# Clearing layer 1's eight tables from SyncE instead of ScalarE, with the wait moved to the first scatter-add

## The chip, the cores and the metric

The kernel runs on one core of one Trainium2 chip. The metric is the device time of one launch in microseconds (us); lower is better. A core has a TensorE (PE), a VectorE (DVE), a ScalarE (ACT), a GpSimd (POOL) and a SyncE (SP), each with its own instruction stream. SP, ACT and POOL can issue DMAs, and all of these run on the same 16 DMA engines.

## The reference

Four graph layers run one after the other on 12,500 nodes of 128 values and 200,000 edges that are sorted by destination. Layer 1, which the change concerns, sums over edges that share a *source*, so its sums go to rows in no order:

```
x = x + L0(relu(layernorm(x)), edge_weight, src, dst)     # messages, segment max over dst, update
x = x + L1(relu(layernorm(x)), ...)                       # below
x = x + L2(relu(layernorm(x)), ...)                       # attention, segment softmax over dst
x = x + L3(relu(layernorm(x)), src, dst)                  # segment sum over dst, linear

L1: xn = batchnorm(x);  mapped = xn @ kernel;  s1, s2 = tanh(sum(xn @ kernel1 * xn)), tanh(sum(xn @ kernel2 * xn))
    e = leaky_relu(s1[src] + s2[dst]);  attn = softmax of e over the edges of one src
    out = segment_sum(attn * mapped[dst], src);  return relu(out)
```

## The kernel before

The program is a row of stages. Each is a block in which every engine has its own stream, and a block ends with all five engines meeting. The stages are `setup_edges`, `setup_nodes`, `load_nodes`, then the stages of layers 0, 1, 2 and 3.

Layer 1 adds its edge rows into eight tables in HBM (`added`, in the code `k.ADD`, 13,440 rows of 130 float32 each). They must be zero before the first row is added. The zeros are written in `setup_nodes`, which comes early: GpSimd sets an SBUF tile `zero` (128 x 1690) to zero, and ScalarE writes it out 9 times for each table, 72 DMAs in all (L351 to L358). Three small writes (`by_rank`, L360) clear the spare rows of three other tables. At the end of its part of the block ScalarE waits until all 75 have landed (L369).

The real work of `setup_nodes` is a search: for each of 104 groups of 128 nodes, where do the node's edges end? It has two levels, and a step b handles one group.

- *tiles* (L395 on VectorE, even groups; L366 on ScalarE, odd groups): compare all 1568 tile heads (`heads`) with the group's node numbers and add up. This gives a row number per node.
- *row* (L403 to L414, VectorE): turns the sum into an index `ends_idx`.
- *gather* (L344, GpSimd): one indirect DMA fetches 128 rows of `dst_float` into `ends_row`.
- *count* (L422, VectorE): counts within the fetched row.

VectorE does these in a fixed order in each step: count of the step three back, then tiles of this step, then row of this step. So the gather of step s has until the beginning of step s+3. There are four slots. ScalarE's loop (52 activations) stands behind the 72 + 3 DMAs in its stream, and VectorE's *row* of group 1 waits for ScalarE's first sum (L402).

After the loop VectorE and TensorE finish the tables `rank_of`, `last_of` and `has_edges`; SyncE, which has waited since it loaded `heads`, stores and reloads `run_ends` (L376 to L379) in the middle of that. Then `load_nodes` begins.

The first scatter-add into the eight tables is L1191 in `layer1_edges`, issued by GpSimd.

Of the kernel before, what the change touches and what calls it, by code (L numbers as in the profile page):

```python
# [26 lines left out]
P = 128  # L27
# [6 lines left out]
ADDERS = SETS * TPG  # L34
W1COLS = P + 2
# [21 lines left out]
def nth4(i, b, less=0):  # L57

    return i * SLOTS + (b + 1 - less)


def after(i, b, d):

    return not isinstance(i, int) or i * SLOTS + b >= d


def uses(i, b, d):

    steps = 1 - (d - b + SLOTS - 1) // SLOTS
    return (b - d) % SLOTS, i if steps == 0 else i + steps  # L70
# [12 lines left out]
def pipelined4(eng, n, lags, deepest, peel_last=False):  # L83


    extra = (deepest + SLOTS - 1) // SLOTS
    end = n - 1 if peel_last else n
    for i in range(min(end, extra + 1)):
        stages(i, n, lags)
    if end > extra + 1:  # L90
        with eng.Fori(extra + 1, end) as i:
            stages(i, n, lags)
    for i in range(end, n + extra):
        stages(i, n, lags)
# [15 lines left out]
class Kit:  # L110
# [37 lines left out]
    def constants(self, ctx):  # L148

        self.ident, self.below, self.ones = (self.sb(ctx, x, [P, P]) for x in ("ident", "below", "ones"))  # L150
        self.above = self.sb(ctx, "above", [P, P])
        self.lane, self.spare = self.sb(ctx, "lane", [P, 1]), self.sb(ctx, "spare", [P, 1])
        self.base_row = self.sb(ctx, "base_row", [1, self.NT], I32)
        self.src_col, self.src_int = self.sb(ctx, "src_col", [P, self.NT]), self.sb(ctx, "src_int", [P, self.NT], I32)
        self.rank_of, self.last_of = (self.sb(ctx, x, [P, self.TN], I32) for x in ("rank_of", "last_of"))
        self.has = self.sb(ctx, "has_edges", [P, self.TN])
        self.settled = ctx.enter_context(self.nc.semaphore("settled"))

    def settle(self, pool):

        pool.sem_inc(self.settled, 1)
# [143 lines left out]
def setup_nodes(k):  # L305
# [3 lines left out]
    s_c1, s_ac1, s_row, s_in, s_id, s_idx, s_c2, s_dve, s_tr, s_st, s_mm, s_cp, s_zero, s_nil = (  # L309
        k.sem("sn_" + x) for x in "headed headed_by_act row in id idx counted dve tr starts mm cp zeroed nil".split())  # L310
    s_got = [k.sem(f"sn_got{b}") for b in range(SLOTS)]
    n = TN // SLOTS
    with ExitStack() as c, nc.Block() as block:
# [4 lines left out]
        c1, c2, rowf, ends = (k.sb(c, f"nd_{n}", [P, TN]) for n in range(4))  # L318
        idx = [k.sb(c, f"ends_idx{b}", [P, 1], I32) for b in range(SLOTS)]
        got = [k.sb(c, f"ends_row{b}", [P, P]) for b in range(SLOTS)]  # L320
        zero = k.sb(c, "zero", [P, 13 * W1COLS])
        junk2 = k.sb(c, "junk2", [P, P])
        endq, startq, flagq, preq, nq, t0, t1, zq = (k.sb(c, f"nq_{n}", [TN, P]) for n in range(8))
        offq = k.sb(c, "offq", [TN, 2])
# [5 lines left out]
        @block.gpsimd  # L330
        def _(pool):
            pool.memset(zero[:], 0.0).then_inc(s_nil, 1)
            pool.iota(nid[:], pattern=[[P, TN]], base=0, channel_multiplier=1,
                      allow_small_or_imprecise_dtypes=True).then_inc(s_id, 1)
            pool.iota(nq[:], pattern=[[1, P]], base=0, channel_multiplier=P,
                      allow_small_or_imprecise_dtypes=True).then_inc(s_id, 1)
            pool.memset(first[:], 0.0).then_inc(s_id, 1)
            pool.memset(zq[:], 0.0).then_inc(s_id, 1)

            with pool.Fori(0, n) as i:  # L340
                for b in range(SLOTS):
                    pool.wait_ge(s_idx, nth4(i, b))
                    k.settle(pool)
                    pool.indirect_dma_start(out=got[b][:], out_offset=None, in_=k.DSTF,  # L344
                                            in_offset=bass.IndirectOffsetOnAxis(ap=idx[b][:], axis=0)
                                            ).then_inc(s_got[b], 16)

        @block.scalar
        def _(act):

            act.wait_ge(s_nil, 1)  # L351
            rows, writes = (k.NP + P) // P, 0
            for t in range(ADDERS):
                flat = k.ADD[t].rearrange("(p a) d -> p (a d)", p=P)
                for r in range(0, rows, 13):
                    w = min(13, rows - r) * W1COLS
                    act.dma_start(flat[:, r * W1COLS:r * W1COLS + w], zero[:, 0:w]).then_inc(s_zero, 16)
                    writes += 1  # L358
            for t in (k.TB0, k.TB1, k.TB2):
                act.dma_start(t[k.NP:, :], zero[:, 0:t.shape[1]]).then_inc(s_zero, 16)  # L360
                writes += 1

            act.wait_ge(s_in, 16)
            act.wait_ge(s_mm, 1)
            with act.Fori(0, TN // 2) as i:
                act.activation(junk_a[:], heads[:], ACT.Sign, bias=nid_half[:, ds(i * 2 + 1, 1)], scale=-1.0,  # L366
                               accum_out=c1[:, ds(i * 2 + 1, 1)]).then_inc(s_ac1, 1)
                act.wait_ge(s_ac1, i + 1)
            act.wait_ge(s_zero, 16 * writes)  # L369

        @block.sync
        def _(sp):
            sp.dma_start(heads[:], k.HEADS.partition_broadcast(P)).then_inc(s_in, 16)
            sp.wait_ge(s_id, 4)
            sp.wait_ge(s_cp, 1)
            sp.dma_start(ENDS[1:].rearrange("(t p) -> t p", p=P), endq[:]).then_inc(s_st, 16)  # L376
            sp.dma_start(ENDS[0:1].unsqueeze(0), first[:]).then_inc(s_st, 16)
            sp.wait_ge(s_st, 32)
            sp.dma_start(startq[:], ENDS[0:k.NP].rearrange("(t p) -> t p", p=P)).then_inc(s_in, 16)  # L379
# [741 lines left out]
def layer1_edges(k):  # L1121
# [11 lines left out]
    with ExitStack() as c, nc.Block() as block:  # L1133
# [25 lines left out]
        @block.sync  # L1159
        def _(sp):  # L1160
            def line_pair(i, b):
                if b % 2:
                    return
                e = ds(i * (SLOTS * G) + b * G, 2 * G)
                if after(i, b, SLOTS):
                    sp.wait_ge(s_dup, nth4(i, b + 1, SLOTS))
                    sp.wait_ge(s_eq, nth4(i, b + 1, SLOTS))
                    k.settle(sp)
                sp.dma_start(rel[b // 2][:], k.REL[e].partition_broadcast(P)).then_inc(ld[b // 2], 16)
                sp.dma_start(lrow[b // 2][:], k.LOW[e].partition_broadcast(P)).then_inc(ld[b // 2], 16)  # L1170
                sp.dma_start(srow[b // 2][:], k.SRCF[e].partition_broadcast(P)).then_inc(ld[b // 2], 16)

            def windows(i, b):
                load_windows(sp, i, b, (0, 1, 2))
            pipelined4(sp, n, ((line_pair, 0), (windows, 0)), DEEPEST)

        @block.gpsimd
        def _(pool):
            pool.iota(iota_t[:], pattern=[[1, TN]], base=0, channel_multiplier=0,
                      allow_small_or_imprecise_dtypes=True).then_inc(s_const, 1)  # L1180

            def add(i, b):
                pool.wait_ge(s_to, nth4(i, b))
                pool.wait_ge(s_py, nth4(i, b))
                k.settle(pool)
                for j in range(TPG):
                    if after(i, b, SETS):
                        slot, times = uses(i, b, SETS)
                        pool.wait_ge(sc[slot][j], times * 16)
                        k.settle(pool)  # L1190
                    pool.indirect_dma_start(out=k.ADD[b % SETS * TPG + j],  # L1191
                                            out_offset=bass.IndirectOffsetOnAxis(ap=to[b][:, j:j + 1], axis=0),
                                            in_=py[b][:, j, :], in_offset=None, compute_op=ALU.add).then_inc(sc[b][j], 16)
            pipelined4(pool, n, ((add, 6),), DEEPEST)
            for b in range(SLOTS):
                for j in range(TPG):
                    pool.wait_ge(sc[b][j], 16 * n)
# [709 lines left out]
def gnn_program(nc, a, out):  # L1907
    with ExitStack() as ctx:
        k = Kit(nc, ctx, a["x"].shape[0], a["src"].shape[0])
        k.constants(ctx)  # L1910
        setup_edges(k, a)
        setup_nodes(k)
        k.X = k.sb(ctx, "X", [P, k.NP])
        k.S1 = k.sb(ctx, "s1_by_node", [P, k.TN])
# [51 lines left out]
```

## Time and profile before

| what | us |
|---|---|
| median of 3 runs | 12405.44 (12399.88 to 12409.87) |
| the profiled execution, its own time | 12413.34 |
| its span (first to last instruction) | 12411.2 |
| `setup_edges` ends, `heads` is loaded | 55.7 |
| the 72 clearing DMAs are issued from ScalarE | 57.2 to 178.9 |
| ScalarE's first activation of the search | 185.8 |
| last count of the search | 397.6 |
| `load_nodes` begins | 408.7 |
| first scatter-add of layer 1 | 3197.2 |

Engines over the whole span: TensorE busy 67%, VectorE 60%, ScalarE 31%, GpSimd 72%. Times in the trace are counted from the beginning of the span. An engine name with a q (ACTq, SPq) is the engine's queue of DMA issues; such a row's duration is how long the issuing took, not the transfer.

### The profile page before, as it was taken

To read this page: it belongs to the slowest core of one execution; us is meant where nothing else is said; L and a number is where in the kernel's file an instruction comes from. 1 tells how busy PE (TensorE), PEld (TensorE's weight loads), DVE (VectorE), ACT (ScalarE), POOL (GpSimd) and SP (SyncE) were. 2 spreads that over 40 slices of the span, in tenths; PEclk is the share of its full clock that TensorE was granted. 3 is DMA by queue.
4 is the path that set the end of the run, shared out by engine and by line. 5 is a ranking of instruction groups with operands and counts; after the bars stand their busy time and mean duration, and the time that the engine had idled before them with its cause. 6 is when DMAs were issued, how large, how long until landed. Compare 5 with 4: busy or idle time off the path is not lost. (4 is left out here: it accounts for less than half of the span.)

```text
span 12411.2 us, 231519 instructions
## 1 busy us (share of the span) xinstructions
PE 8255.1 (67%) x43525; PEld 6069.9 (49%) x43525; DVE 7391.8 (60%) x19758; ACT 3809.7 (31%) x8650; POOL 8932.8 (72%) x7813
## 2 busy tenths in 40 slices
PE   0389999987655555555307999999999933333334
PEld 0256666655555555555305666666666622333333
DVE  3433333344555555555586999999999972222224
ACT  3122222221333333333203555555555501111111
POOL 2377777762688888888607888888888737777776
PEclk9999999995677777777658999999999955555555
DMA  5267777750577777777754666666666514555554
GB/s 226 63 178 207 212 209 208 209 139 19 123 142 140 140 143 142 140 141 143 138 144 137 167 167 167 167 166 167 167 168 167 149 47 125 130 129 129 129 129 124
DMA packets 2399712, 1842.19 MB, mean 148 GB/s; under 512 B 458290, under 2 KB 2102507, under 8 KB 2399068
## 3 DMA queue, kind: packets, MB, share of 16 engines
q1 hardware_dynamic: 1819878, 1246.40, 36.2%
q0 software_dynamic: 399616, 461.34, 20.6%
q10 hardware_dynamic: 180144, 133.66, 3.7%
q8 instruction: 23, 0.38, 0.0%
q14 instruction: 51, 0.42, 0.0%
HBM read 1314.36 MB, written 529.39 MB: 149 GB/s over the span
## 5 line engine op out<-in xcount | busy, mean ns | idle before, releaser
L1191 POOL DMA_INDIRECT added<-e_py,e_to x1568 | 2458.3, 1568 | 497.2 <-issue 381.3
L1501 POOL DMA_INDIRECT e_got<-by_node,e_idx x1568 | 1923.9, 1227 | 446.4 <-issue 374.4
L1812 POOL DMA_INDIRECT e_got<-by_node,e_idx x1568 | 1480.0, 944 | 633.7 <-issue 456.9
L709 POOL DMA_INDIRECT e_got<-by_node,e_idx x1568 | 1493.6, 953 | 489.1 <-issue 425.9
L1331 PE MATMUL e_pY<-e_mx,e_eq 128*128 128x130 f32 x3136 | 655.7, 373 | 1321.7 <-DVE e_mx L1268 1321.1
L1864 PE MATMUL e_pC<-ident,e_got 128*128 128x128 f32 x1568 | 435.6, 433 | 1337.9 <-DMA e_got<-by_node,e_idx 1336.3
L1331 PEld LDWEIGHTS e_pY<-e_mx,e_eq 128*128 128x128 f32 x3136 | 568.2, 271 | 1376.1 <-issue 723.0
L1864 PEld LDWEIGHTS e_pC<-ident,e_got 128*128 128x128 f32 x1568 | 280.5, 217 | 1492.8 <-issue 1294.2
L1832 DVE TENSOR_TENSOR_SCAN e_scan<-e_keep,e_scan,e_pC 128x512 f32<-128x512 bf16 x391 | 500.3, 1280 | 736.3 <-PE e_pT L1872 735.4
L1321 PE MATMUL e_pX<-e_win,e_oh 128*128 128x130 f32 x3136 | 819.9, 353 | 21.2 <-DVE e_low L1215 21.2
L1849 ACT COPY e_row<-e_pT 128x512 f32<-128x512 f32 x392 | 229.8, 586 | 1823.9 <-PE e_pT L1872 1822.5
L1236 DVE TENSOR_TENSOR e_to<-e_away,src_col 128x4 int32<-128x4 f32 x392 | 64.6, 165 | 1148.3 <-DMA added<-e_py,e_to 1144.7
L1322 PE MATMUL e_pX<-s_by_node,e_low 128*128 128x104 f32 x3136 | 716.6, 319 | 0.0
L719 DVE COPY e_idx<-src_int 128x4 int32 (+1 forms) x392 | 73.7, 189 | 1043.2 <-DMA e_got<-by_node,e_idx 1029.5
L1321 PEld LDWEIGHTS e_pX<-e_win,e_oh 128*128 128x128 f32 x3136 | 655.3, 258 | 21.3 <-DVE e_low L1215 21.3
L1678 PE MATMUL e_pM<-e_oh,e_win 128*128 128x128 f32 x3136 | 638.2, 285 | 18.8 <-DVE e_mT L1562 5.9
L1322 PEld LDWEIGHTS e_pX<-s_by_node,e_low 128*128 128x128 f32 x3136 | 640.2, 253 | 0.0
L1678 PEld LDWEIGHTS e_pM<-e_oh,e_win 128*128 128x128 f32 x3136 | 474.9, 191 | 323.9 <-issue 253.8
L1300 ACT ACTIVATE e_ee<-e_l 128x4 f32<-128x4 f32 x392 | 80.5, 205 | 1800.2 <-DVE e_l L1260 1786.9
L735 DVE TENSOR_TENSOR_SCAN e_scan<-e_new,e_scan,e_pB 128x512 f32<-128x512 bf16 x391 | 500.2, 1279 | 185.3 <-PE e_pT L792 87.1
L1679 PE MATMUL e_pM<-ident,e_got 128*128 128x128 f32 x3136 | 607.0, 275 | 0.0
L591 POOL DMA_INDIRECT by_rank<-n_B,n_idx x208 | 199.4, 959 | 548.6 <-DVE n_idx L606 504.3
(266 smaller groups left out, 23848.1 us busy)
## 6 DMA issues: line engine op xcount, KB each, us to landing
edge_rows<-e_row SPq DMA_DIRECT2D x784, 256.0 KB, 2.5
e_rel<-rank_in_window SPq DMA_DIRECT2D x588, 256.0 KB
e_win<-by_rank SPq DMA_DIRECT2D x2352, 64.0 KB
edge_rows<-e_row SPq DMA_DIRECT2D x392, 272.0 KB
e_new<-new_run SPq DMA_DIRECT2D x392, 256.0 KB
e_srow<-src_float SPq DMA_DIRECT2D x196, 512.0 KB
e_ea<-w_padded SPq DMA_DIRECT2D x196, 512.0 KB, 4.3
e_win<-by_rank SPq DMA_DIRECT2D x1176, 65.0 KB
```

The costliest lines, as they stand in the source:

```text
L709: pool.indirect_dma_start(out=got[b][:, j, :], out_offset=None, in_=plain, in_offset=bass.IndirectOffsetOnAxis(ap=idx[b][:, j:j + 1], axis ...
L735: dve.tensor_tensor_scan(out=scan[b % 2][:], data0=new[b // 2][:, (b % 2) * G:(b % 2 + 1) * G], data1=pB[b % 2][:], op0=ALU.add, op1=ALU.m ...
L1191: pool.indirect_dma_start(out=k.ADD[b % SETS * TPG + j], out_offset=bass.IndirectOffsetOnAxis(ap=to[b][:, j:j + 1], axis=0), in_=py[b][:, ...
L1321: pe.matmul(bank[:, j % H, 0:W1COLS], oh[b % 2][:, at], win[b][:, j, :], start=True, stop=True)
L1322: last = pe.matmul(bank[:, j % H, W1COLS:], low[b % 2][:, at], k.S1[:], start=True, stop=True)
L1331: last = pe.matmul(pY[b % 2][j // H][:, j % H, :], eq[b][:, j, :], mx[b % 2][:, j, :], start=True, stop=True)
L1501: pool.indirect_dma_start(out=got[b][:, j, :], out_offset=None, in_=plain, in_offset=bass.IndirectOffsetOnAxis(ap=idx[b][:, j:j + 1], axis ...
L1678: pe.matmul(pM[:, at], win[b][:, j, :], oh[b][:, at], start=True, stop=False)
L1679: pe.matmul(pM[:, at], got[b][:, j, :], k.ident[:], start=False, stop=True)
L1812: pool.indirect_dma_start(out=got[b][:, j, :], out_offset=None, in_=plain, in_offset=bass.IndirectOffsetOnAxis(ap=idx[b][:, j:j + 1], axis ...
L1832: dve.tensor_tensor_scan(out=scan[b][:], data0=keep[b][:], data1=pC[b][:], op0=ALU.mult, op1=ALU.add, initial=0.0 if first else scan[1 - b ...
L1864: last = pe.transpose(pC[b][:, j * P:(j + 1) * P], got[b][:, j, :], k.ident[:])
```

## The change

The tile `zero` becomes a tile that lives for the whole program, and its clearing gets a semaphore of its own, `adders_emptied` (`k.emptied`). The 72 writes are issued by SyncE, right behind its load of `heads`. ScalarE keeps only the three `by_rank` writes. No engine waits for the 72 writes at the end of `setup_nodes`. GpSimd waits for all 72 in `layer1_edges`, ahead of the first scatter-add.

```diff
+        self.zero, self.emptied = self.sb(ctx, "zero", [P, 13 * W1COLS]), ctx.enter_context(self.nc.semaphore("adders_emptied"))
...
         @block.scalar
             act.wait_ge(s_nil, 1)
-            rows, writes = (k.NP + P) // P, 0
-            for t in range(ADDERS):
-                flat = k.ADD[t].rearrange("(p a) d -> p (a d)", p=P)
-                for r in range(0, rows, 13):
-                    w = min(13, rows - r) * W1COLS
-                    act.dma_start(flat[:, r * W1COLS:r * W1COLS + w], zero[:, 0:w]).then_inc(s_zero, 16)
-                    writes += 1
+            writes = 0
             for t in (k.TB0, k.TB1, k.TB2):
                 act.dma_start(t[k.NP:, :], zero[:, 0:t.shape[1]]).then_inc(s_zero, 16)
                 writes += 1
...
         @block.sync
             sp.dma_start(heads[:], k.HEADS.partition_broadcast(P)).then_inc(s_in, 16)
+            sp.wait_ge(s_nil, 1)
+            rows, k.emptyings = (k.NP + P) // P, 0
+            for t in range(ADDERS):
+                flat = k.ADD[t].rearrange("(p a) d -> p (a d)", p=P)
+                for r in range(0, rows, 13):
+                    w = min(13, rows - r) * W1COLS
+                    sp.dma_start(flat[:, r * W1COLS:r * W1COLS + w], zero[:, 0:w]).then_inc(k.emptied, 16)
+                    k.emptyings += 1
             sp.wait_ge(s_id, 4)
             sp.wait_ge(s_cp, 1)
...
         # layer1_edges, gpsimd, behind its iota and ahead of add()
+            pool.wait_ge(k.emptied, 16 * k.emptyings)
```

ScalarE's stream in `setup_nodes` before. The DMA rows are issues; the ACTIVATE is the body of its loop.

```order
L357 DMA added<-zero 128x1690 x8
L357 DMA added<-zero 128x130
L360 DMA by_rank<-zero 128x128
L360 DMA by_rank<-zero 128x130
L360 DMA by_rank<-zero 128x128
L365 UNCONDITIONAL_BRANCH
L365 ISA
L366 ACTIVATE junk_a,nd<-heads,node_id_half 128x1568
```

(The first two rows stand eight times in a row there, once for each table.) The same stream after, from the same place:

```order
L355 DMA by_rank<-zero 128x128
L355 DMA by_rank<-zero 128x130
L355 DMA by_rank<-zero 128x128
L360 UNCONDITIONAL_BRANCH
L360 ISA
L361 ACTIVATE junk_a,nd<-heads,node_id_half 128x1568
```

Nothing but three DMAs is left ahead of the activations. SyncE's stream in `setup_nodes` before:

```order
L371 UNCONDITIONAL_BRANCH
L373 DMA heads<-tile_heads 128x1568
L376 DMA run_ends<-nq 104x128
L377 DMA run_ends<-first_end 1x1
L379 DMA nq<-run_ends 104x128
```

And after, where the two `added` rows again stand eight times:

```order
L366 UNCONDITIONAL_BRANCH
L368 DMA heads<-tile_heads 128x1568
L375 DMA added<-zero 128x1690 x8
L375 DMA added<-zero 128x130
L379 DMA run_ends<-nq 104x128
L380 DMA run_ends<-first_end 1x1
L382 DMA nq<-run_ends 104x128
```

The clearing now stands between the load of `heads` and the three DMAs of `run_ends`. The instructions of VectorE, TensorE and GpSimd keep their order.

## Rows read from the trace of the kernel before

**Rows 1.** Waits, window 55 to 400 us: engine, line, releaser, total, times, longest.

```profile
PE pn_t L457 <- DVE nd L427: 363.0, 1, 363.0
ACT junk_a L366 <- issue: 155.2, 1, 155.2
POOL ends_row L344 <- DVE ends_idx L412: 131.4, 3, 124.2
DVE nd L403 <- ACT junk_a L366: 125.1, 1, 125.1
```

**Rows 2.** Timeline, 55 to 190 us: start, duration, engine, line, operation.

```profile
55.70 0.36 SPq L373 DMA_DIRECT2D heads<-tile_heads  x1
57.24 121.65 ACTq L357 DMA_DIRECT2D added<-zero  x72
60.01 0.22 DVE L386 TENSOR_SCALAR node_id_half<-node_id 128x104 f32<-128x104 f32 x1 [19.59 <-DMA heads<-tile_heads]
...
62.21 0.15 DVE L414 CAST ends_idx<-nd 128x1 int32<-128x1 f32 x1
63.28 1.10 POOL L344 DMA_INDIRECT ends_row<-dst_float,ends_idx  x1 [5.51 <-DVE ends_idx L414]
178.92 6.53 ACTq L360 DMA_DIRECT2D by_rank<-zero  x3
185.76 1.60 ACT L366 ACTIVATE junk_a<-heads,node_id_half 128x1568 f32<-128x1568 f32 x1 [155.24 <-issue]
...
187.67 0.15 DVE L412 TENSOR_SCALAR ends_idx<-nd 128x1 int32<-128x1 f32 x1
...
188.63 0.94 POOL L344 DMA_INDIRECT ends_row<-dst_float,ends_idx  x1 [124.25 <-DVE ends_idx L412]
```

**Rows 3.** Timeline, 192 to 201 us.

```profile
192.00 0.94 POOL L344 DMA_INDIRECT ends_row<-dst_float,ends_idx  x1 [0.30 <-issue]
...
195.47 0.35 DVE L422 TENSOR_SCALAR_CACHE_REDUCE junk<-ends_row,node_id 128x128 f32<-128x128 f32 x1 [4.98 <-DMA ends_row<-dst_float,ends_idx]
...
197.95 0.15 DVE L414 CAST ends_idx<-nd 128x1 int32<-128x1 f32 x1 [0.18 <-DVE nd L406]
198.07 0.35 DVE L422 TENSOR_SCALAR_CACHE_REDUCE junk<-ends_row,node_id 128x128 f32<-128x128 f32 x1
...
198.66 0.15 DVE L412 TENSOR_SCALAR ends_idx<-nd 128x1 int32<-128x1 f32 x1 [0.17 <-DVE nd L403]
198.89 0.94 POOL L344 DMA_INDIRECT ends_row<-dst_float,ends_idx  x1 [5.95 <-DVE ends_idx L412]
198.89 0.35 DVE L422 TENSOR_SCALAR_CACHE_REDUCE junk<-ends_row,node_id 128x128 f32<-128x128 f32 x1
```

**Rows 4.** Tile `ends_row`: whole stage, then the gather of 63.28 alone.

```profile
L344 POOL DMA_INDIRECT ends_row<-dst_float,ends_idx x104: 938/943/1102, 63.3 to 393.6; - x104
DMA to landing us min/median/max: 2.4/2.4/6.9
...
DMA to landing us min/median/max: 6.9/6.9/6.9
```

**Rows 5.** Windows: stretch, its length, busy us of each engine, PEclk, DMA share, GB/s.

```profile
57.00:198.00 141.00, 0.00 (x0) 0.00 (x0) 7.46 (x21) 10.16 (x12) 4.70 (x9) 1.00 1.01 405
190.00:200.00 10.00, 0.00 (x0) 0.00 (x0) 4.52 (x17) 8.40 (x10) 2.83 (x3) 1.00 0.79 299
198.00:298.00 100.00, 0.00 (x0) 0.00 (x0) 76.54 (x258) 77.95 (x92) 48.10 (x51) 1.00 0.10 33
```

**Rows 6.** DMA, window 50 to 320 us: queue totals, issues with time to landing.

```profile
q10 hardware_dynamic: 10800, 56.11, 51.9%
...
added<-zero ACTq DMA_DIRECT2D x64, 845.0 KB, 20.2
```

**Rows 7.** Timeline, 287 to 409 us: the loop's steady part and its end.

```profile
287.15 1.60 ACT L366 ACTIVATE junk_a<-heads,node_id_half 128x1568 f32<-128x1568 f32 x1 [0.37 <-ACT junk_a L366]
289.22 1.60 ACT L366 ACTIVATE junk_a<-heads,node_id_half 128x1568 f32<-128x1568 f32 x1 [0.37 <-ACT junk_a L366]
...
397.60 0.35 DVE L422 TENSOR_SCALAR_CACHE_REDUCE junk<-ends_row,node_id 128x128 f32<-128x128 f32 x1 [1.21 <-DMA ends_row<-dst_float,ends_idx]
...
408.66 19.93 SPq L481 DMA_DIRECT2D X<-in_x_dram  x13
```

**Rows 8.** Waits of SyncE's queue, window 0 to 400 us.

```profile
SPq L375 <- DVEq L432: 343.2, 1, 343.2
```

**Rows 9.** Line L1191, GpSimd's scatter-add: duration ns min/median/max, first and last start.

```profile
L1191 POOL DMA_INDIRECT added<-e_py,e_to x1568: 1541/1542/1810, 3197.2 to 6131.2; - x196
```

**Rows 10.** Windows in layer 0, columns as in rows 5 (the first is PE).

```profile
930.00:1240.00 310.00, 287.34 (x1469) 189.09 (x1469) 115.56 (x184) 72.20 (x122) 235.02 (x247) 0.94 0.76 206
2640.00:2660.00 20.00, 17.70 (x67) 11.75 (x66) 2.65 (x3) 3.53 (x7) 6.57 (x7) 0.66 0.61 111
```

More of the change, by code:

```diff
@@ L320, in setup_nodes @@
         got = [k.sb(c, f"ends_row{b}", [P, P]) for b in range(SLOTS)]
-        zero = k.sb(c, "zero", [P, 13 * W1COLS])
+        zero = k.zero
         junk2 = k.sb(c, "junk2", [P, P])
```

## The prediction

> **What bounds the kernel now.** The stages follow each other and each ends with all engines meeting, so I read the one stage that the change touches, `setup_nodes`, and ask how much earlier it ends. I began with the waits of this stretch: TensorE waits 363.0 us in one piece for VectorE's last work, VectorE waits 125.1 us in one piece for ScalarE's first activation, and ScalarE has 155.2 us of "issue" ahead of that activation [rows 1]. The timeline says what the issue is: 121.65 us for the 72 clearing writes and 6.53 us for the three small ones, 57.24 to 185.45; the first activation starts at 185.76 [rows 2]. The windows say why issuing is slow: from 57 to 198 us the DMA engines are full (share 1.01, 405 GB/s), and a clearing write lands 20.2 us after its issue, so ScalarE is held to the pace of the transfers [rows 5, 6]. VectorE has all it needs for group 0 at 60.01 but is stuck at group 1 until 187.67. So this stretch is a line of three things: clearing (DMA), then the search (VectorE, with a gather in each step), then 11 us of closing work up to 408.66 [rows 7].
>
> **Part 1, the 72 issues leave ScalarE.** ScalarE's first activation can start when `node_id_half` is there: 60.01 + 0.22, about 60.3, instead of 185.76, if the three small issues are through by then. They took 6.53 us behind a full queue [rows 2]; at that price they would be through at 63.8, 3.5 us later. In an empty queue I take them as short, and 0 for them; 3.5 is the bound. VectorE's index of group 1 came 1.91 us behind the start of the activation (187.67 - 185.76) and the gather 0.96 us behind that index [rows 2], so the index comes near 62.4, where VectorE itself is done with group 0 at 62.36. GpSimd's gather of group 0 stands at 63.28, and two gathers in a row start 1.25 us apart (0.94 + 0.30 [rows 3]), so gather 1 starts near 64.5 instead of 188.63: 124.1 us earlier. If nothing else changed, that would be the gain.
>
> **Part 2, the search now runs beside the clearing.** This is the price. A gather landed 6.9 us after its issue at 63.28, while the engines were full, against a median of 2.4 [rows 4]. The same is seen from VectorE: gather 1 was issued at 188.63, inside the full stretch, and VectorE was held until 195.47, 6.84 us; the gather of 192.00 was used at 198.89, 6.89 us [rows 2, 3]. The order count (three back), tiles, row makes a cycle of it. From the start of count s: if step s+3 is odd, count and row end in a new index 0.74 us later (198.07 to 198.66 + 0.15); if even, tiles come in between, 2.63 us (195.47 to 197.95 + 0.15) [rows 3]. From the index GpSimd needs 0.8 us (187.67 + 0.15 to 188.63, and 198.10 to 198.89), then 6.85 us until the data is used. So three steps take 0.8 + 6.85 + 0.74 or + 2.63, in turn; six steps take 18.7 us, 3.11 us a step. Without the load, counts 3 to 103 stand from 198.89 to 397.60, 1.99 us a step [rows 3, 7].
>
> How long does the load last? 56.11 MB went through the clearing queue, from 57.24 to about 198: the share is 1.01 until then, and the window 190 to 200 still has 0.79 [rows 5, 6]. Now gathers ride along. In the unloaded stretch they hold the DMA engines at a share of 0.10 at about 50 gathers in 100 us [rows 5], 0.2 us each; some 43 of them add 8.6 us. So the load ends near 205, and gathers issued by then are used up to 207.
>
> The sum: count 1 starts at 64.5 + 6.85 = 71.4. From there to 207 there are 135.6 / 3.11 = 43.6 steps, so the search stands at count 44.6. The other 58.4 take 58.4 x 1.99 = 116.2 us, and the last count starts at 323.2 instead of 397.60. The stage ends 74.4 us earlier. ScalarE does not hold it: its activations are 2.07 us apart, one for two groups [rows 7], and beside a slower VectorE it only runs ahead.
>
> Here a rule of the Trainium skill bears on the price (DMA: Bandwidth & Descriptors, "Queues, rings and completion order"): each DMA engine goes round the queue rows that have work and drains a packet of typically 9 to 17 descriptors from one before it turns to the next. The row first: 56.11 MB in 10800 packets over 16 engines at 405 GB/s is 0.2 us a packet on average, and a full row of the clearing (1690 x 4 B) takes 0.27 us. By the rule, as an estimate, a gather would wait 9 to 17 such rows, 2.4 to 4.5 us, on top of its 2.4: landing at 4.8 to 6.9. The trace agrees with the upper end (6.9). By the lower end a step would cost 2.4 us, and the gain would be about 100 us; the measured 6.85 decides.
>
> **Part 3, SyncE takes the issues.** Its next DMA in the old order is the store of `run_ends`, and for that its queue had waited 343.2 us [rows 8]. At the same pace, 121.65 us, the issuing ends near 180 to 190. The store is wanted at about 325, so this costs nothing; the cover is some 135 us, and only a search that ended before 205 would use it up. `heads` is issued ahead of the clearing on the same queue, and its landing can't get later than with ScalarE's writes beside it. The three `run_ends` transfers, `load_nodes` and everything behind find an empty DMA system, as before.
>
> **Part 4, the waits.** ScalarE's wait at the end of the stage falls away: before, all had landed at 198, two hundred us ahead of the end, so its removal gives nothing. GpSimd's new wait stands ahead of the first scatter-add, at 3197.2 before [rows 9]; the clearing has then been done for some 2900 us. It stands outside the loop, once. Price 0, even were the clearing ten times slower.
>
> **The time.** The profiled execution took 12413.34, 7.9 above the median of the runs shown. Its own time less 74.4 is 12338.9; for the median of runs I forecast 12405.4 - 74.4 = 12331.
>
> **The rivals.**
> *A, the load costs little.* With the clearing in flight the gathers would be used as fast as unloaded, since the loaded gathers all fell in a moment of a fresh or emptying queue. Then the search runs at 1.99 throughout: about 68 + 102 x 1.99 = 271, gain 127, time 12278. Against it: the three gathers of 63.28, 188.63 and 192.00 lie at both ends of the clearing and say the same.
> *B, the load costs more.* A steady stream of gathers is not three single ones, and they could queue behind each other. With 10 us instead of 6.85 a step costs 4.16 us, gain 51, time 12354. With the 20.2 us of a clearing write [rows 6] it costs 7.6 us, gain 20, time 12386. At worst no gather gets through until the clearing ends, or ScalarE's small writes wait for SyncE's backlog: then the search starts where it starts now, time 12405. For it: nothing in the rows but the 20.2; against it: the gather of 192.00 was issued while the last ones were on their way, and took 6.9 like the first.
> *C, slower.* Layer 0 is bound by TensorE: 287 of 310 us busy at a granted clock of 0.94, and near its end, at 2640, the clock is 0.66 while TensorE is just as busy [rows 10]. So part of the time it is at the lower of its two levels. In this kernel layer 0 would come 74 us sooner behind the idle set-up. If the grant depended on the rest ahead and fell to 0.5 for part of layer 0, a stretch that now takes 310 us would cost some 235 us more (TensorE's 287 us become 540, and the 23 us that it idles take up little), 0.76 us for each us. Some 100 us of that layer at the low level eat the gain, and beyond 130 the kernel is slower by over 0.2%; at 200 us the time is 12331 + 152 = 12483. Against it: TensorE is idle for 400 us ahead of layer 0 before and for 325 after, and the clock read 1.00 through all of it.
>
> **How the numbers follow.** Forecast with its own range 12305 to 12355: 60%. A: 14%. B: 22%, of which half lies under 12380. C: 4%. About 0.2%, 25 us, is what a measurement of this kernel can tell from no change. Faster by more than that: 60 + 14 + 11 and a little of B's edge, 86%; within: 10%; slower: 4%. The range reaches from near A's 12278, which I let stand just outside as its extreme, to the middle of B: 12282 to 12376.
>
> **What would show it.** In the new profile: ScalarE's first activation at 60 to 64; the clearing as one row of SyncE's queue from about 57 to 180 to 190; counts (L422 before) about 3.1 us apart until near 205 and 2.0 behind; gathers landing at 6.9 in the first part; last count near 323; `load_nodes` near 334; from there to the end every stage as long as before. It is wrong if the gathers' landing under load is not 6 to 8 us, if the load ends outside 198 to 215, or if a stage behind `load_nodes` changes its length.

## The result

| | us |
|---|---|
| before, median of 4 runs | 12407.63 (12399.88 to 12409.87) |
| after, median of 4 runs | 12331.92 (12324.33 to 12337.31) |
| ratio after to before | 0.9939, 95% interval 0.9924 to 0.9954 |
| forecast | 12331, range 12282 to 12376 |

The kernel became 76 us faster. The profiled execution of after took 12333.07, its span is 12331.0.

### The profile after

The timeline of after at the beginning of the search, in the columns of [rows 2]. Line numbers have moved: L361 is the old L366, L425 the old L422, L345 the old L344, and L375 is the clearing.

```profile
54.91 0.36 SPq L368 DMA_DIRECT2D heads<-tile_heads  x1
...
56.45 2.30 ACTq L355 DMA_DIRECT2D by_rank<-zero  x3
...
59.26 0.22 DVE L389 TENSOR_SCALAR node_id_half<-node_id 128x104 f32<-128x104 f32 x1 [18.79 <-DMA heads<-tile_heads]
...
59.77 1.60 ACT L361 ACTIVATE junk_a<-heads,node_id_half 128x1568 f32<-128x1568 f32 x1 [29.20 <-DVE node_id_half L389]
...
62.53 1.10 POOL L345 DMA_INDIRECT ends_row<-dst_float,ends_idx  x1 [5.56 <-DVE ends_idx L415]
...
63.94 0.94 POOL L345 DMA_INDIRECT ends_row<-dst_float,ends_idx  x1 [0.30 <-issue]
...
69.89 0.35 DVE L425 TENSOR_SCALAR_CACHE_REDUCE junk<-ends_row,node_id 128x128 f32<-128x128 f32 x1 [5.89 <-DMA ends_row<-dst_float,ends_idx]
...
71.17 0.35 DVE L425 TENSOR_SCALAR_CACHE_REDUCE junk<-ends_row,node_id 128x128 f32<-128x128 f32 x1 [0.67 <-DMA ends_row<-dst_float,ends_idx]
```

ScalarE's three small issues take 2.30 us, and the first activation starts at 59.77, where it stood at 185.76. Gather 1 starts at 63.94 and its count at 71.17 (forecast 64.5 and 71.4). SyncE's queue over the whole stretch:

```profile
56.45 129.75 SPq L375 DMA_DIRECT2D added<-zero  x72
326.70 0.33 SPq L379 DMA_DIRECT2D run_ends<-nq  x1
...
336.19 19.95 SPq L484 DMA_DIRECT2D X<-in_x_dram  x13
```

The issuing ends at 186.2, and 140 us pass before SyncE is wanted again: the cover named in part 3 was there. `load_nodes` starts at 336.19 instead of 408.66 [rows 7], 72.5 us earlier. The waits of after, 55 to 340 us, answer to [rows 1]:

```profile
PE pn_t L460 <- DVE nd L430: 290.3, 1, 290.3
...
DVE junk L425 <- DMA ends_row<-dst_float,ends_idx: 73.2, 49, 5.9
```

The 125.1 us that VectorE waited for ScalarE are gone. In their place stand 73.2 us, in 49 pieces, for gathers: the price of part 2. The windows say when it is paid (columns as in [rows 5]), and the share falls off between 200 and 205:

```profile
100.00:150.00 50.00, 0.00 (x0) 0.00 (x0) 22.92 (x79) 41.03 (x49) 15.09 (x16) 1.00 1.02 413
...
200.00:205.00 5.00, 0.00 (x0) 0.00 (x0) 2.55 (x8) 0.00 (x0) 2.02 (x3) 1.00 0.34 122
205.00:210.00 5.00, 0.00 (x0) 0.00 (x0) 3.64 (x13) 0.00 (x0) 1.25 (x2) 1.00 0.06 19
```

The view of the tile `ends_row`, window 100 to 180 us, has the landing:

```profile
L345 POOL DMA_INDIRECT ends_row<-dst_float,ends_idx x25: 942/942/946, 101.3 to 177.5; - x25
...
DMA to landing us min/median/max: 6.7/6.8/7.1
```

The view of the count's line, window 60 to 203 us, has the number of counts:

```profile
L425 DVE TENSOR_SCALAR_CACHE_REDUCE junk<-ends_row,node_id x43: 345/346/348, 69.9 to 202.7; 128x128 f32<-128x128 f32 x43
```

With the DMA engines full, all 25 gathers of the middle landed 6.7 to 7.1 us after their issue. By 202.7 VectorE stood at its 43rd count; from the second (71.17) that is 131.6 / 41 = 3.21 us a step (forecast 3.11). The last count started at 325.00:

```profile
325.00 0.35 DVE L425 TENSOR_SCALAR_CACHE_REDUCE junk<-ends_row,node_id 128x128 f32<-128x128 f32 x1 [1.20 <-DMA ends_row<-dst_float,ends_idx]
```

Those are 61 steps in 122.3 us, 2.00 each, where before had 1.99.

The spans of the two profiled executions differ by 80.2 us, so a further 7.7 us arise behind the start of `load_nodes`. They have no one place: layer 0 (from its first edge load to the loads of its update) took 1992.6 us before and 1988.3 after, layer 1 and the last layer are some 2 us shorter each. The runs of one kernel lie up to 13 us apart, so these 7.7 us are not shown to come from the change.

### The profile page after: what moved, and what is told of

Read it like the earlier page. It is cut to its first block and busy times, and to the rows that moved or that the text cites. A ratio compares the mean times of both kernels' runs of the same rounds, so it can differ in the third digit from the quotient of the medians.

```text
span 12331.0 us, 231520 instructions
## 1 busy us (share of the span) xinstructions
PE 8248.3 (67%) x43525; PEld 6063.7 (49%) x43525; DVE 7383.2 (60%) x19758; ACT 3809.5 (31%) x8650; POOL 8930.0 (72%) x7813
```

## The experiments

Of each run I read three places: the start of `load_nodes` (it ends the stage of the search), the first scatter-add of layer 1, and the time. A single time is worth about 10 us: from the first scatter-add to the end of the span the 12 profiles took between 9209 and 9223 us, with instructions that are the same. So a run with one time only (all but before, after, e1 and e7) is judged by its places, which come earlier. The kernel before, run beside e9 and e10, took 12417.3 in its one time there, 10 us above its median here.

| run | writes beside the search | last count | `load_nodes` | first scatter-add | time |
|---|---|---|---|---|---|
| before | 72, ahead of it | 397.6 | 408.7 | 3197.2 | 12407.6 |
| after | 72 | 325.0 | 336.2 | 3120.8 | 12331.9 |
| e1_idle_stage | 0 | 267.8 | 279.0 | 3075.3 | 12290.6 |
| e2_half | 36 | 297.3 | 308.5 | 3105.6 | 12320.1 |
| e3_rows7 | same bytes, shorter rows | 317.6 | 328.8 | 3112.2 | 12325.7 |
| e4_rows3 | same bytes, shorter still | 324.5 | 335.6 | 3121.2 | 12332.4 |
| e5_wait_early | 72 | 324.8 | 336.1 | 3122.7 | 12339.1 |
| e6_act_behind | 72, from 169 us on | 325.9 | 337.1 | 3122.6 | 12347.4 |
| e7_two_gaps | 0 | 267.6 | 278.7 | 3061.8 | 12280.0 |
| e8_half_single | 36, one in flight | 280.7 | 291.9 | 3089.9 | 12305.3 |
| e9_half_depth2 | 36, two in flight | 286.8 | 298.0 | 3097.0 | 12318.0 |
| e10_half_depth4 | 36, four in flight | 296.3 | 308.0 | 3108.0 | 12331.8 |

### e1_idle_stage: is it the clearing that slows the search?

A function `clear_tables(k, eng, first, last)` issues, on engine `eng`, those of the 72 writes whose number, counted from 0, is `first` or more and under `last`. The diffs from here on are shortened; their comments say in which stage and stream the lines stand. Line numbers move with each run: in a profile row the tile names tell what it is, `ends_row<-` the gather, `junk<-ends_row` the count, `added<-zero` the clearing.

```diff
         # setup_nodes, sync: the 72 writes are gone
         # normalize_only("n1"), sync
+            clear_tables(k, sp, 0, 44)
         # layer1_tables, sync, behind the five weight loads
+            clear_tables(k, sp, 44, 72)
```

> The 72 clearing writes leave the set-up stage: SyncE issues 44 of them in the normalisation ahead of layer 1 (94 us without any DMA) and 28 behind the weight loads of the next stage. Theory (the search pays 1.1 us a step for running beside the clearing): the search is unloaded from its start, gathers land at 2.4 us throughout, last count near 270 instead of 325, load_nodes near 282 instead of 336.2, layer 1 not later otherwise; about 12277 us, 127 below the kernel before and 54 below the changed one. Rival 1 (the 45 loaded steps are slow for another reason, such as ScalarE's activations running beside VectorE's compares): last count stays near 325, time about 12332. Rival 2 (the clearing costs wherever it stands): the normalisation or the table stage grows by 30 us or more, time about 12300 to 12330.

Measured: 12290.58 (12290.17 to 12292.71), ratio to before 0.9909 (0.9893 to 0.9926). The view of `ends_row` over the stage:

```profile
L358 POOL DMA_INDIRECT ends_row<-dst_float,ends_idx x104: 940/942/1100, 62.4 to 264.0; - x104
L431 DVE TENSOR_SCALAR_CACHE_REDUCE junk<-ends_row,node_id x104: 345/346/348, 65.0 to 267.8; 128x128 f32<-128x128 f32 x104
...
DMA to landing us min/median/max: 2.4/2.5/3.8
```

103 steps in 202.8 us, 1.97 each, with ScalarE's activations beside them exactly as in after. So rival 1 is out: the clearing and nothing else made the slow steps, and it cost the search 57.2 us (325.0 - 267.8). The total is 14 us over the expected 12277, though. The normalisation is not the cause: it takes 44 writes in a stretch without any other DMA, and from the update's loads to the next stage's loads e1 took 238.8 us (2535.7 to 2774.5) and after 240.7. The loss stands in the table stage behind it, where 28 writes run beside indirect scatters: from its first load to the first scatter-add e1 took 300.8 us and after 288.3. The waits of after and then of e1 over that stage:

```profile
DVE t_xs L1069 <- DMA by_rank<-t_row,t_idx: 165.3, 46, 8.3
```

```profile
DVE t_xs L1078 <- DMA by_rank<-t_row,t_idx: 176.3, 46, 13.0
```

VectorE waits there for scatters in both, 11.0 us more with the writes. That stage too waits for DMAs to land; the expectation had called it free. Rival 2 was right that the table stage grows, and wrong by how much: 12.5 us, not 30 or more.

### e7_two_gaps: the version that loses neither

```diff
         # pair_tables("n0"), sync, behind the three weight loads
+            clear_tables(k, sp, 0, 28)
         # normalize_only("n1"), sync
+            clear_tables(k, sp, 28, 72)
```

> Of the 72 writes SyncE issues 28 behind the weight loads of layer 0's table stage, where VectorE computes statistics for 50 us and no DMA runs, and 44 in the normalisation ahead of layer 1, as the idle-stage run did. Theory (a write costs nothing where no DMA is waited for; the idle-stage run lost 12.5 us only by its 28 writes beside the scatters of the table stage of layer 1): search as in the idle-stage run, load_nodes at 279, layer 1's first scatter-add 12 us earlier than there, near 3063, time about 12278. Rival (the 28 writes cost wherever they stand): layer 0's first stage is 10 us or more longer, time about 12290.

Measured: 12279.97 (12279.43 to 12282.40), ratio to before 0.9899 (0.9882 to 0.9915): 127 us faster than before and 52 faster than after. SyncE's queue in the two gaps:

```profile
304.43 37.74 SPq L314 DMA_DIRECT2D added<-zero  x28
363.51 6.86 SPq L590 DMA_DIRECT2D by_node<-n_A  x3
...
2682.03 67.79 SPq L314 DMA_DIRECT2D added<-zero  x44
2774.14 1.29 SPq L1042 DMA_DIRECT2D t_k<-in_L_gnn_kernel_dram  x3
```

The issues end 21 and 24 us ahead of the next DMA that SyncE has to issue. The transfers end later, so the room is smaller: the DMA share of 0.63 over 350 to 364 and of 0.58 over 2754 to 2774 puts their ends near 359 and 2766, some 5 and 8 us ahead (an estimate from these shares). The first scatter-add came 13.5 us earlier than in e1, and 2783.1 us behind `load_nodes`, against 2784.6 in after. So the clearing costs nothing here that these places could show, and the search ends as early as in e1.

### e2_half: does the price go with the loaded steps?

```diff
         # setup_nodes, sync
-            (the loop of 72 writes)
+            clear_tables(k, sp, 0, 36)
         # n1: 36 to 44; layer1_tables: 44 to 72
```

> 36 of the 72 writes (four tables) stay in the set-up stage, the others go where the idle-stage run has them. Theory: the load ends near 130, some 20 steps at 3.1 us and 82 at 2.0, last count near 296, load_nodes near 307: half of the cost of the overlap is back. Rival (the price is a fixed one for a start beside a full queue, not per loaded step): last count near 325 as with 72 writes, or near 270 as with none.

Measured: last count 297.3 (forecast 296), `load_nodes` 308.5. Half of the writes cost 29.5 us over e1's search, all of them 57.2. The first 20 counts took 59.7 us for 19 steps, 3.14 each. So the price goes with the number of loaded steps, and a fixed price is out. The time, 12320.11 of one run, also holds the 12 us of the table stage.

### e6_act_behind: whose queue is it?

```diff
         # setup_nodes, scalar, behind the loop of 52 activations
+            clear_tables(k, act, 0, 72)
```

> ScalarE issues the 72 writes, but behind its 52 activations instead of ahead of them. Theory (what gained was that the activations no longer stand behind the issues, whoever issues): unloaded steps until about 168, then about 45 loaded steps at 3.1 us, last count 325 to 332, load_nodes 336 to 343, time within 10 us of the changed kernel. Rival (it needs SyncE's queue): the issues on ScalarE hold the search up again, last count near 390.

Measured: last count 325.9, `load_nodes` 337.1, one us from after. The 72 issues stood on ScalarE from 169.2 on; gathers landed 2.4 to 2.5 us after their issue before that and about 7.0 us behind it (window 180 to 215 us):

```profile
L358 POOL DMA_INDIRECT ends_row<-dst_float,ends_idx x11: 941/943/947, 181.3 to 213.0; - x11
...
DMA to landing us min/median/max: 6.8/7.0/7.2
```

Neither SyncE nor the early start of the clearing matters: the gain came from letting the activations go ahead of the issues, and the price is the same wherever in the search the load falls. The one time, 12347.44, missed its bound by 5 us; its stages up to the first scatter-add are within 2 us of after, and from there to the end it has the longest stretch of the 12 profiles (9223 us). That the 5 us are spread between runs is likely and not shown.

### e5_wait_early: what is the moved wait worth?

```diff
         # setup_nodes, sync, last
+            sp.wait_ge(k.emptied, 16 * k.emptyings)
         # layer1_edges, gpsimd
-            pool.wait_ge(k.emptied, 16 * k.emptyings)
```

> The changed kernel with the wait for the 72 writes put back to the end of the set-up stage (SyncE waits, GpSimd's wait ahead of the first scatter-add is gone). Theory (the wait's place is worth nothing): all writes have landed near 202, load_nodes begins at 336 as in the changed kernel, time 12325 to 12337. Rival (the moved wait carries part of the gain): load_nodes later than 336.

Measured: `load_nodes` at 336.1 against 336.2. The wait's place is worth nothing in this kernel, since the writes have landed some 130 us before the stage ends (near 202 in after, end at 336). The time, 12339.14, is 2 us beyond the range that I gave; the difference from after arises behind the stage (2 us up to the first scatter-add, 4 us behind it). In e1 and e7 a late wait is needed, because the writes are issued later.

### e3_rows7 and e4_rows3: is the delay a number of rows?

```diff
-                for r in range(0, rows, 13):
-                    w = min(13, rows - r) * W1COLS
+                for r in range(0, rows, 7):        # e4: 3
+                    w = min(7, rows - r) * W1COLS  # e4: 3
```

> The changed kernel with the same bytes cleared in 120 writes whose rows hold 3640 bytes instead of 6760 (7 table rows at a time instead of 13). Theory T1 (a gather waits for a fixed number of the clearing's rows at each DMA engine, so its delay goes with their size): the delay of 4.5 us on top of 2.4 falls to 2.4, gathers land at 4.8 us under load, steps of 2.4 us, last count near 297. Rival T2 (the delay is set by the bytes in flight or by the writing to HBM, not by the row): gathers land at 6.9 still, last count near 325.

> As the run with 3640-byte rows, but 280 writes with rows of 1560 bytes. T1: the delay falls to 1.0 us, gathers land near 3.4 us under load, last count near 275 if the clearing still moves over 380 GB/s and SyncE issues 280 writes in time (at 0.42 us or more each, 118 us or more). T2: 6.9 us, last count near 325. If the issue becomes the limit, the DMA share falls below 1 and the load is light for that reason: then the GB/s of the stretch says so.

Measured, in the DMA view of 100 to 180 us, of after, e3 and e4 in turn:

```profile
added<-zero SPq DMA_DIRECT2D x36, 845.0 KB
ends_row<-dst_float,ends_idx POOLq DMA_INDIRECT x25, 6.8
```

```profile
added<-zero SPq DMA_DIRECT2D x66, 455.0 KB, 6.2
ends_row<-dst_float,ends_idx POOLq DMA_INDIRECT x28, 5.8
```

```profile
added<-zero SPq DMA_DIRECT2D x130, 195.0 KB
ends_row<-dst_float,ends_idx POOLq DMA_INDIRECT x27, 6.1
```

```profile
DMA packets 20150, 28.53 MB, mean 357 GB/s; under 512 B 2583, under 2 KB 19710, under 8 KB 20149
```

The last line is the rate of e4 in that view; after moved 413 GB/s and e3 400. Both forecasts missed. Rows of 6760, 3640 and 1560 bytes gave 6.8, 5.8 and 6.1 us. T1, a fixed number of rows, had 4.8 and 3.4 for the shorter ones and is out: on top of 2.4 us the delays are worth about 16, 23 and 53 rows (estimates from the rates in these views, over 16 engines). T2's 6.9 took for granted that as many bytes are under way as in after. The agreement that the prediction noted between the trace and the upper end of the Trainium skill's packet rule (DMA: Bandwidth & Descriptors, "Queues, rings and completion order") is therefore not borne out as a number of descriptors: at 3640 bytes its range would be 3.7 to 4.9 us as an estimate, at 1560 bytes 3.0 to 3.5, and the measured landings are over both. The search followed the landing again: 2.82 us a step in e3 (132.7 us for 47 steps), where the cycle of the prediction gives (2 x (0.8 + 5.8) + 3.37) / 6 = 2.76. In e4 the DMA engines moved 357 GB/s instead of 413 and the load lasted until about 229, which ate what the shorter landing gave.

These two runs changed the depth of the queue together with the row, which their expectations did not reckon with. A clearing write of e3 landed 6.2 us after its issue, against 20 to 21 us for the 845 KB writes ([rows 6] and e2 below). So about 2.5 MB at most were under way in e3 (6.2 us at 400 GB/s, an estimate), against some 8 MB by the same measure. In e4 no landing of a write is recorded, but its issuing ended at 226.2, only some 3 us ahead of the end of the load; in after that was 16 us (186.2 to 202). The next runs leave the row as it is and change the depth alone.

### e8_half_single, e9_half_depth2, e10_half_depth4: is it the depth of the queue?

```diff
         # ahead of issue i: e8 waits for write i-1; e9 for i-2 and e10 for i-4, by two or four semaphores in turn, as here
+                if at >= len(sems):
+                    eng.wait_ge(sems[at % len(sems)], 16 * (at // len(sems)))
```

> As the half run (36 writes beside the search, the others in later stages), but SyncE waits for each write to land before it issues the next, so that one write of 845 KB is in flight instead of ten. Theory T3 (a gather's delay comes from taking turns with the clearing at each DMA engine, whatever the depth of the clearing's queue): a gather that falls into a write is delayed like before, one that falls between two is not: landings spread from 2.4 to 6.9 us, median near 5. Rival T4 (the depth of the queue makes the delay): landings stay under 4 us. With one in flight I expect 4 to 5 us a write, the load to end near 220 and the last count between 285 and 300.

> As the run with one write in flight, with two in flight (two semaphores in turn). If the delay of a gather grows with the data queued ahead of it at the DMA engines and levels off (about 6 us of queued transfers gave 5.8, 20 us gave 6.9, one write at a time 2.4 to 4.4), landings under load have a median of 4 to 5.5 us, the DMA share is near 1 and the last count near 290. If it is only the bubbles between single writes that kept landings short, two in flight already give 6.9.

> Four in flight, 3.4 MB, about 8 us of transfers. Growing and levelling off: median 6 to 6.9 us, last count 295 to 297 as in the half run without a limit. Rival: the delay needs the full ten in flight, landings stay under 5.5 us.

Measured with the 36 writes of e2. DMA view of e8 (60 to 200 us, some 20 us of it behind the end of the load), then of e9 and of e10 (70 to 105), and of e2 (70 to 105), where nothing limits the depth:

```profile
added<-zero SPq DMA_DIRECT2D x31, 845.0 KB, 3.5
ends_row<-dst_float,ends_idx POOLq DMA_INDIRECT x64, 2.6
```

The tile `ends_row` in e8 while the load lasts, 60 to 178 us:

```profile
DMA to landing us min/median/max: 2.4/2.8/4.4
```

```profile
DMA packets 2712, 13.04 MB, mean 373 GB/s; under 512 B 465, under 2 KB 721, under 8 KB 2711
...
ends_row<-dst_float,ends_idx POOLq DMA_INDIRECT x14, 4.3
```

```profile
DMA packets 2909, 14.44 MB, mean 413 GB/s; under 512 B 467, under 2 KB 723, under 8 KB 2908
...
ends_row<-dst_float,ends_idx POOLq DMA_INDIRECT x11, 6.9
```

```profile
added<-zero SPq DMA_DIRECT2D x19, 845.0 KB, 21.4
ends_row<-dst_float,ends_idx POOLq DMA_INDIRECT x11, 7.0
```

One in flight: gathers land 2.4 to 4.4 us after their issue, the DMA engines move some 260 GB/s in all and the load is over near 180. Two: 4.3 us in the median at 373 GB/s. Four: 6.9 us at 413 GB/s, and ten (21.4 us from a write's issue to its landing, at 2.1 us of transfer each) give no more than that. So the delay rises with the depth up to four writes of 845 KB and levels off. T4 holds up to the level. T3 as it was put is out, since no gather of e8 took over 4.4 us. But e8 does not tell taking turns from waiting behind a queue: a single write is 2.1 us of transfers (845 KB at 405 GB/s), and 2.4 + 2.1 is about the 4.4 that was seen. What fits e8, e9 and e10 is that a gather waits for transfers that were queued ahead of it, up to some 4.5 us of them. That is argued from these numbers; no run shows the order inside a DMA engine.

The level of 4.5 us above the unloaded landing is what the forecast rested on. What sets it is open, and so is the effect of the row: the 5.8 us of e3, with at most 2.5 MB under way, lie between e9 (1.7 MB, 4.3 us) and e10 (3.4 MB, 6.9 us), so they need no effect of the row. A run with short rows and a deep queue would tell; there is none. The last counts go with the landing: 280.7, 286.8 and 296.3 us, and 297.3 in e2.

## Why the prediction was right

**What bounds the stage.** It was read as a line of clearing, search and closing work. The runs bear that out: e6 and after differ in who issues the clearing and when, and their stages end 1 us apart; e1 takes the clearing away, and the stage ends 130 us earlier than before (279.0 against 408.7).

**Part 1.** Forecast: gather 1 moves 124.1 us forward. Measured 188.63 to 63.94, 124.7. The bound of 3.5 us for the three small issues was not used: they took 2.30 and ended before `node_id_half` was there.

**Part 2.** This is the term that decided. Forecast: 43.6 steps at 3.11 us until 207, then 58.4 at 1.99, last count 323.2. Measured: 41 steps at 3.21 from 71.17 to 202.72, 61 at 2.00, last count 325.00. Three gathers of before, at the two ends of the clearing, had told the landing under load to within 0.1 us, and the fixed order count, tiles, row turned it into a cycle. The step was 0.1 us short because a count begins 0.13 to 0.25 us behind the landing in the steady stream. From gather to count it is 7.1 us on average over the loaded steps of after, not 6.85; the gathers of 188.63 and 192.00 had been used within 0.03 us of their landing. One pair of after, timeline of 120 to 135 us:

```profile
122.65 0.94 POOL L345 DMA_INDIRECT ends_row<-dst_float,ends_idx  x1 [1.45 <-DVE ends_idx L415]
...
129.77 0.35 DVE L425 TENSOR_SCALAR_CACHE_REDUCE junk<-ends_row,node_id 128x128 f32<-128x128 f32 x1 [1.76 <-DMA ends_row<-dst_float,ends_idx]
```

Had the search been assumed to run at its unloaded rate, the forecast would have been 12278, and e7 (12280) shows that this is what the kernel can do, only not with this change. The load's end was forecast at 205; the window from 200 to 205 has a DMA share of 0.34, so it was about 202. The 0.2 us that each gather was charged on the DMA engines was somewhat high: 43 of them lengthened the clearing by some 5 us, not 8.6.

**Part 3 and part 4.** SyncE was free 140 us before its next DMA (forecast 135). The moved wait is worth nothing, shown by e5.

**Rival A** (no price for the load) fell with the 25 gathers at 6.8 us, and e1 shows the search that it had forecast, which needs the load gone. **Rival B** was right in its doubt that three gathers are few, but a steady stream of them landed no later; at 10 us the last count would have been near 347. **Rival C** (TensorE's clock falls in layer 0): the granted clock over 620 to 2580 us was 0.95 in both kernels, and layer 0 took 1988 to 1993 us in all 12 profiles, with starts from 546 to 676 us. So its length did not follow how long TensorE had idled ahead of it. What the clock would do after a still shorter rest, no run shows.

The agreement of 1 us between 12331 and 12331.92 is partly luck. Inside the stage two errors nearly cancelled: 41 loaded steps at 0.1 us more each cost 4 us, and 2.6 loaded steps fewer, since the load ended near 202, gave 3 us back (2.6 x 1.12). The stage gave 72.5 us and not 74.4, and the remaining 3 us between the medians are within the spread of runs. That every stage behind `load_nodes` keeps its length held to some 4 us at most (layer 0, 1992.6 and 1988.3 us).

## What to carry to other kernels

A bulk transfer moved "into the background" is not free for a pipeline whose steps wait for small DMAs: read the landing of a small DMA at the moments where the bulk one is already in flight, and put it into the cycle of the pipeline, with the number of steps that fall into the load. Look for stretches in which the DMA engines do nothing at all (here VectorE's statistics of 50 us in layer 0's table stage and a normalisation of 94 us) and put bulk writes there, with the wait at the first reader. Where such a transfer has to run beside a pipeline bound by DMA latency, keep one or two in flight instead of filling the queue: for 36 writes the last count came at 280.7 and 286.8 instead of 297.3. The issuing engine is then held longer in the waits between its issues (SyncE until near 180 in e8), so it has to be one that nobody needs.

## What the runs showed of the hardware

The landing of a 64 KB gather issued by GpSimd rose from 2.4 us to a level of 6.8 to 7.0 beside a full stream of 845 KB writes, and stayed there whether 4 or 10 of them were in flight, and whether SyncE or ScalarE issued them. With two in flight it was 4.3 us in the median, at the cost of a tenth of the rate of the DMA engines (373 against 413 GB/s); with one, 2.4 to 4.4 us at 260 GB/s. Rows of 1560 bytes in place of 6760 lowered the rate from 413 to 357 GB/s, with the DMA share still above 1 (1.06 over 100 to 160 us). An engine that issues such writes is held to their pace: the 72 issues took ScalarE 121.7 us and SyncE 129.8 us, about as long as the transfers, less the ten or so writes that were still under way at the end.
